# An attention and FFN kernel on eight cores: its weight stream paced at 0.7 items per step, its slot loans closed earlier, its mean matmul one item later and the first FFN unit's inputs fetched ahead

## The chip, the cores and the metric

The kernel runs on all 8 cores of one Trainium2 chip, two dies of four cores. Each core works on one half of the rows of one of four sequences. The metric is the device time of the slowest core in microseconds. Before the change it is 1650.59 us, the median of three runs (1647.57 to 1653.64).

## The reference

x has the shape (4, 4096, 1024). The attention part works with T = 4096 rows, 16 heads, 32 rotary columns and 32 value columns per head:

```python
q = (x @ Wq).reshape(b, t, H, HD).transpose(0, 2, 1, 3)
q = rms_norm(q, q_g)
kv = x @ Wkv
k = rms_norm((kv @ Wk)..., k_g)
v_c = (kv @ Wv)...
scores = einsum('bhtr,bhsr->bhts', q[..., :ROPE], k) / sqrt(HD)
out_c = softmax(causal(scores)) @ v_c
x = _layernorm(x + pad(out_c) @ Wo)
```

The FFN part quantizes: a weight w becomes clip(round(w / mean|w|), -1, 1) times the mean of its absolute values, and an activation is rounded to 127 steps of its row's largest absolute value. With these, x = layernorm(x + down(silu(gate(x)) * up(x))), where INNER is 4096.

## The kernel before, in words

Each core computes 2048 query rows against 4096 key rows, and the FFN for its 2048 rows. The program is written as five queues, one per engine. A queue is filled by Python generators that run in turn: `op` (line 42) appends an instruction with the semaphore values that it waits for. What is appended first to an engine's queue runs first on it, so the order in which the generators are called is the order of the work. Every engine is in order: what waits holds up all behind it.

**Attention** (`attention`, line 803) has four query tiles tc of 512 rows, four head groups gi and 8 tc + 8 key blocks sc: 320 steps, numbered here from 0. Tile 0 has steps 0 to 31, tile 1 32 to 95, tile 2 96 to 191, tile 3 192 to 319. A step has four score matmuls (line 820), two exps on ScalarE (line 833), and for the block two steps back four matmuls each for the denominator (775) and the values (786). Diagonal blocks are masked on GpSimd (841, 846). After a head group, `chain` (756) divides on VectorE.

**Projections** (`projections`, 610) make queries, keys and values from x tiles c5 = 2 to 7 in pieces, one per attention step, until step 90.

**Layernorm** (`wo_ln1`, 697): behind each query tile four row tiles go through the output projection (707), layernorm and row quantization. They are put in two pieces per step; tiles 0 to 3 in steps 35 to 46, 4 to 7 in 98 to 110, 8 to 11 in 194 to 206, 12 to 15 behind attention.

**The weight stream** (`stream_step`, 327) takes one item per call from the list `order`: for each of the three FFN weights 16 sums (slices of |w|, in turn on VectorE, line 349, and ScalarE, line 353), then the mean by a matmul with ones (361), then 16 quantizations on VectorE (375, 378) with a store to `scr_w`. Of the weights 0 and 2 the last three slices stay in their slots ("keep"). `stream_prefetch` (313) issues a slice's load on SP as soon as a slot is free. A slot is one of `fw`: slots 0 to 2 for good; 8, 10 and 12 lent by x tile 4's keys, values and queries, 9 and 11 by tile 6's (`lent`, 237). `end_loan(c5)` (397) stops new loads into the slots lent by tile c5, `take_back(c5)` (404) is called where the tile's projections begin and runs stream items until its slots are empty.

The main loop (1196) advances by one part of attention, calls a piece of the projections, adds 0.55 items per step (0.65 once the projections are done, 0.2 per part with the FFN on), and runs that many stream items. When all sums and kept slices are done (`n_main`), the FFN starts.

**The FFN** (`ffn`, 1140) has eight units of 256 rows. A unit has an up part (`up`, 946; 256 matmuls at 965, with Tanh on ScalarE, 978, and products on VectorE, 984 and 996), a quantization (1037, 1040) with transposes through DMA, and a down part (`down`, 1063; 128 matmuls at 1088). `prologue` (921) issues the two transposes of a unit's inputs and four small VectorE operations for its scale factors. `load_w` (900) loads weight slices into four buffers, which lie on slots 5 and 6. A down part does not begin while layernorm pieces wait. Beside attention an FFN advances by about seven matmuls per step; what is left then runs alone. Behind attention the units alternate between two sets of buffers.

Names in the trace: `ps_w`, `ps_sc`, `ps_den`, `ps_pv` are PSUM banks, `R` and `S` the large SBUF regions in which slots, weight buffers and FFN tiles lie, `qb` the quantized slice, `PT` the exps.

## Time and profile before

| | |
|---|---|
| median of three runs | 1650.59 us |
| profiled execution, its own time | 1655.67 us |
| its span on the slowest core (core 4) | 1654.1 us |
| spans of the eight cores | 1630.3 to 1654.1 us |
| TensorE matmul busy | 1290.8 us (78%), 7456 instructions |
| VectorE busy | 823.5 us (50%) |
| ScalarE busy | 816.1 us (49%) |
| GpSimd busy | 315.0 us (19%) |
| DMA | 283.07 MB, mean 171 GB/s |

Times in the trace count from the first instruction of the core. Attention begins at 93 us and its last matmul ends at 1178 us. A wait is idle time of an engine right before an instruction, with what ended it. Idle time costs something only where the end of the kernel hangs on that engine.

### The profile page before, as it was taken

The page shows a single profiled execution, that of the slowest core. Times are in us where ns is not written, and L with a number is a line of the kernel's source. Part 1 is how long each engine was busy: PE and PEld are TensorE (multiplying, and loading weights), DVE is VectorE, ACT ScalarE, POOL GpSimd, SP SyncE. Part 2 cuts the span into 40 slices and gives each one's busy share as a digit, 9 for nine tenths or more (in the row PEclk, how much of TensorE's full clock was granted, in tenths as well). Part 3 has the DMA queues.
Part 4 walks back from the last instruction along what each step waited for, and adds up shares of the span by engine and source line. Part 5 has one row for each costly group of instructions (what it writes and reads, how often), then busy time and mean ns, then how long its engine had stood idle before and what let it go on. Part 6 is the DMA issues. An engine that isn't in the chain of part 4 may idle for free.

```text
span 1654.1 us, 22891 instructions; the slowest of 8 cores (1630.3 to 1654.1 us)
## 1 busy us (share of the span) xinstructions
PE 1290.8 (78%) x7456; PEld 442.9 (27%) x7494; DVE 823.5 (50%) x1164; ACT 816.1 (49%) x986; POOL 315.0 (19%) x350
## 2 busy tenths in 40 slices
PE   2676585688676599798788999889859999797966
PEld 0222121122121122222222222222324444343422
DVE  2326785445776477334644243333566672635522
ACT  2576554877777477575465777668300110110100
POOL 1034402023212020502005020410220020302021
PEclk8876686677575699799898999899979999998978
DMA  9894764937687497433425142433367585765645
GB/s 256 259 283 125 216 205 164 235 121 236 190 295 237 158 291 216 118 102 102 139 104 145 60 138 80 103 103 103 102 163 213 179 196 193 169 211 156 188 140 153
DMA packets 146514, 283.07 MB, mean 171 GB/s; under 512 B 91744, under 2 KB 92000, under 8 KB 133088
## 3 DMA queue, kind: packets, MB, share of 16 engines
q1 hardware_dynamic: 144816, 272.70, 54.1%
q0 software_dynamic: 1584, 8.91, 3.4%
q8 instruction: 64, 1.05, 0.3%
q14 instruction: 50, 0.41, 0.1%
HBM read 235.96 MB, written 33.55 MB: 163 GB/s over the span
## 4 chain that ended last, share of the span: by engine, by line
PE 52%; DVE 15%; issue 10%; DMA 9%; ACT 8%; POOL 3%; SPq 2%; DVEq 0%; ACTq 0%; POOLq 0%
PE ps_w L965 13%; PE ps_w L1088 7%; PE ps_sc L820 6%; ACT PT L833 5%; PE ps_sc L965 5%; PE ps_sc L1088 4%; PE ps_den L775 4%; PE ps_pv L786 3%; DMA R<-R 3%; DMA R<-scr_w 2%; DVE S L768 2%; PE ps_w L540 2%; DVE st L683 2%; DVE qb L375 1%; PE ps_w L707 1%
## 5 line engine op out<-in xcount | busy, mean ns | idle before, releaser
L833 ACT ACTIVATE PT<-ps_sc,negM 128x1024 bf16<-128x1024 f32 (+3 forms) x640 | 593.7, 984 | 218.0 <-PE ps_sc L820 214.8
L965 PE MATMUL ps_w<-R,S 128*128 128x512 fp8e4 x1208 | 313.5, 390 | 52.9 <-DMA R<-scr_w 30.1
L820 PE MATMUL ps_sc<-qn,khat 32*128 32x512 bf16 (+3 forms) x1280 | 205.0, 396 | 58.9 <-ACT PT L833 52.7
L1088 PE MATMUL ps_w<-R 128*128 128x512 fp8e4 x448 | 127.5, 416 | 42.7 <-DMA R<-R 39.0
L965 PEld LDWEIGHTS ps_w<-R,S 128*128 128x128 bf16 x1208 | 100.8, 99 | 221.0 <-issue 136.5
L841 POOL TENSOR_TENSOR PT<-PT,tri 128x512 bf16<-128x512 bf16 x64 | 79.5, 1242 | 407.6 <-ACT PT L833 405.8
L978 ACT ACTIVATE R<-ps_w,xsT 128x512 f32<-128x512 f32 x76 | 52.3, 688 | 179.5 <-PE ps_w L965 171.6
L775 PE MATMUL ps_den<-PT,ones 128*32 128x512 bf16 (+3 forms) x1280 | 131.4, 401 | 11.5 <-POOL PT L846 6.8
L965 PE MATMUL ps_sc<-R,S 128*128 128x512 fp8e4 x560 | 127.2, 384 | 8.1 <-DMA R<-scr_w 8.1
L846 POOL TENSOR_SCALAR PT<-PT,hflag_sb 128x512 bf16<-128x512 bf16 x64 | 112.5, 1757 | 103.0 <-ACT PT L833 102.9
L786 PE MATMUL ps_pv<-PT,vtok 128*32 128x512 bf16 (+3 forms) x1280 | 129.8, 396 | 0.0
L984 DVE SCALAR_TENSOR_TENSOR R<-R,ps_w 128x512 f32<-128x512 f32 x76 | 52.1, 686 | 146.6 <-ACT R L978 146.6
L820 PEld LDWEIGHTS ps_sc<-qn,khat 32*128 32x128 bf16 x1280 | 54.1, 93 | 245.5 <-issue 240.9
L686 POOL TENSOR_SCALAR mv<-mv 128x1 f32<-128x1 f32 x32 | 7.1, 223 | 542.5 <-DVE mv L685 542.5
L1040 DVE TENSOR_SCALAR R<-R 128x512 bf16<-128x512 f32 x128 | 62.0, 525 | 74.6 <-POOL R L1037 53.7
L978 ACT ACTIVATE R<-ps_sc,xsT 128x512 f32<-128x512 f32 x35 | 24.0, 687 | 148.9 <-PE ps_sc L965 126.6
L1037 POOL TENSOR_SCALAR R<-R,fs 128x512 f32<-128x512 f32 x96 | 66.5, 704 | 112.5 <-DVE fs L1029 69.5
L965 PEld LDWEIGHTS ps_sc<-R,S 128*128 128x128 bf16 x560 | 55.3, 99 | 76.8 <-issue 13.1
L425 ACT ACTIVATE S<-ps_w 128x512 bf16<-128x512 f32 x48 | 28.7, 597 | 86.5 <-PE ps_w L568 49.7
L996 DVE TENSOR_TENSOR R<-R,ps_w 128x512 f32<-128x512 f32 x67 | 46.0, 686 | 50.0 <-PE ps_w L965 48.1
L1001 DVE TENSOR_REDUCE am<-R 128x1 f32<-128x512 f32 x96 | 65.8, 686 | 9.9
L378 DVE TENSOR_SCALAR qb<-qb 128x2048 fp8e4<-128x2048 int8 x48 | 63.9, 1331 | 8.2 <-DVE qb L375 7.9
(186 smaller groups left out, 1396.6 us busy)
## 6 DMA issues: line engine op xcount, KB each, us to landing
R<-scr_w SPq DMA_DIRECT2D x192, 512.0 KB, 4.5
R<-wffn SPq DMA_DIRECT2D x67, 1024.0 KB, 7.7
scr_w<-qb SPq DMA_DIRECT2D x48, 256.0 KB, 5.9
khat<-wffn SPq DMA_DIRECT2D x10, 1024.0 KB, 10.9
vtok<-wffn SPq DMA_DIRECT2D x9, 1024.0 KB, 13.3
R<-xt POOLq DMA_DIRECT2D x7, 1024.0 KB, 13.7
R<-scr_x SPq DMA_DIRECT2D x12, 512.0 KB, 5.8
y<-R SPq DMA_DIRECT2D x12, 512.0 KB, 7.3
```

The source lines that it names most:

```text
L378: t2 = st["fi"] = dve(lambda e, o=o: e.tensor_scalar(fq[o], fi, 1.0, None, ALU.min, saturate=False), [t, t_fq[o]])
L775: pe(lambda e, j=j: e.matmul(ps_den[32 * j:32 * j + 32, stc:512], ones32[:], PT[pp][:, j * 512 + stc:j * 512 + 512], start=(sc == 0), stop ...
L786: t = pe(lambda e, j=j, h=h: e.matmul(ps_pv[32 * j:32 * j + 32, stc:512], vtok[:, h:h + 32], PT[pp][:, j * 512 + stc:j * 512 + 512], start ...
L820: t = pe(lambda e, j=j, gi=gi, tc=tc, kc=kc, stc=stc: e.matmul(ps_sc[:, j * 512 + stc:j * 512 + 512], khat[32 * j:32 * j + 32, kc:kc + 128 ...
L833: t = act(lambda e, hf=hf, pp=pp, stc=stc: e.activation(PTr[pp][:, 2 * hf:2 * hf + 2, stc:512], PSr[:, 2 * hf:2 * hf + 2, stc:512], AF.Exp ...
L841: t = pool(lambda e, pp=pp, stc=stc: e.tensor_tensor(PTr[pp][:, :, stc:stc + 128], PTr[pp][:, :, stc:stc + 128], tri.rearrange("p (r n) -> ...
L846: t = pool(lambda e, pp=pp, stc=stc: e.tensor_scalar(PTr[pp][:, :, stc:stc + 128], PTr[pp][:, :, stc:stc + 128], hflag[:, 0:1], None, ALU. ...
L965: t = pe(lambda e, c=c, b=b, kw=kk[w], i=i: e.matmul(wring.bufs[b], xqT[u % 2][:, i * 1024 + c * 128:i * 1024 + c * 128 + 128], wbuf[kw][: ...
L978: tt = act(lambda e, k=k, b=b, ti=ti: e.activation(tg[k], wring.bufs[b], AF.Tanh, scale=xsT[:, ti:ti + 1]), [t, t_xs[u], tg_free[k]])
L1001: t_am.append(dve(lambda e: e.tensor_reduce(am[:, p + 8 * i + io:p + 8 * i + io + 1], hh, AX, ALU.max, apply_absolute_value=True), [t3]))
L1037: t1 = pool(lambda e, cs=cs, hh=hh: e.tensor_scalar(hm[hh], hs.h[i][:, cs:cs + 512], fs[:, p + 6 + i:p + 7 + i], MAGIC, ALU.mult, ALU.add) ...
L1088: t = pe(lambda e, c=c, ic=ic, b=b, kw=kw, i=i: e.matmul(wring.bufs[b], hs.hqT[i][:, ic * 128:ic * 128 + 128], wbuf[kw][:, c * 512:(c + 1) ...
```

## The change

It does six things. (1) `projections` calls `end_loan(c5 + 2)` at the sixth piece of an even tile c5 instead of `end_loan(c5 + 1)` at every tile's third: the slots that tiles 4 and 6 lend are closed at steps 13 and 45 instead of 26 and 56. They are taken back at steps 31 and 61 as before. (2) The mean's matmul and the two VectorE operations behind it are a function of their own, `weight_scale`, which runs at the start of the next stream item. (3) A sum is VectorE's when its number divides by 3 (6 of 16) instead of 2 (8 of 16). (4) 0.7 items per step instead of 0.55 and 0.65. (5) `prologue` is split into `fetch` (the transposes) and `factors` (the VectorE operations). (6) `first_fetch` issues unit 0's transposes and its first four weight loads as soon as the projections are done, all main loads are issued and slots 5 and 6 are read; `ffn` then leaves the waits of these buffers as they are.

```diff
+        def weight_scale():
+            a, t2 = st["mean"]
+            st["mean"] = None
+            w = wring.take()
+            t2 = pe(lambda e: e.matmul(
+                wring.bufs[w][:, 0:1], onesf, wsum[:, a:a + 1], start=True, stop=True),
+                [t2, wring.free[w], t_const], True)
+            t2 = dve(lambda e: e.tensor_scalar(
+                swb[:, a:a + 1], wring.bufs[w][:, 0:1], 1.0 / float(INNER * D), 1e-5,
+                ALU.mult, ALU.max), [t2])
+            wring.give(w, t2)
+            st["scl"] = dve(lambda e: e.reciprocal(wscl[:, a:a + 1], swb[:, a:a + 1]), [t2])
...
             if st["item"] >= len(order):
                 return
+            if st["mean"]:
+                weight_scale()
             it = order[st["item"]]
...
-                if b % 2 == 0:
+                if b % 3 == 0:
                     t = dve(lambda e, k=k, n=n: e.tensor_reduce(
...
                 if b == 15:
-                    t2 = dve(lambda e, a=a: e.tensor_reduce(
-                        wsum[:, a:a + 1], wabs[:, 16 * a:16 * a + 16], AX, ALU.add), st["sum"])
...
+                    st["mean"] = (a, dve(lambda e, a=a: e.tensor_reduce(
+                        wsum[:, a:a + 1], wabs[:, 16 * a:16 * a + 16], AX, ALU.add), st["sum"]))
...
-                if n_of[c5] == 3:
-                    end_loan(c5 + 1)
+                if n_of[c5] == 6 and c5 % 2 == 0:
+                    end_loan(c5 + 2)
...
-        def prologue(u):
+        def fetch(u):
...
+            t_in[u] = [t_xqT[0], t_xqT[1]]
+
+        def factors(u):
...
-            t_in[u] = [t_xqT[0], t_xqT[1]]
...
-                prologue(u)
+                fetch(u)
+            if u < 8 and t_in[u] is not None and t_xs[u] is None:
+                factors(u)
             return u < 8 and t_in[u] is not None
+
+        def first_fetch():
+            if (t_in[0] is None and ln_done[0] >= 2 and st["load"] >= n_mainl
+                    and not busy & {5, 6}):
+                for k in range(NW):
+                    w_free[k] = s_free[5 + k // 2]
+                fetch(0)
+                load_w(NW)
...
-            for k in range(NW):
-                w_free[k] = list(t_f0)
+            if not nwl[0]:
+                for k in range(NW):
+                    w_free[k] = list(t_f0)
...
-            items += 0.2 if ffn_on[0] else 0.65 if st["proj"] else 0.55
+            items += 0.2 if ffn_on[0] else 0.7
...
+            if st["proj"] and ffn_it[0] is None:
+                first_fetch()
             if st["item"] >= n_main and st["proj"] and ffn_it[0] is None:
```

Counted in the two programs' orders: the FFN starts behind step 107 instead of 123; stream items done by then are the same. In steps 0 to 106 stand 40 sums and 34 quantizations (kept slices among them) instead of 32 and 32. Unit 0's up part ends at step 144 instead of 160, unit 1's at 202 instead of 218, unit 3's with the last step instead of 92 matmuls behind it. Instructions on each engine are the same in number but for six sums that are ScalarE's instead of VectorE's.

On SyncE's queue, where unit 0's inputs (line 149) and first weight slices (`R<-scr_w`) are issued, between the loads of the stream (`R<-wffn`) and the loads and stores of the layernorm (`xo`, `scr_x`, `scr_xq`), before:

```order
L146 DMA scr_x<-r_t 128x1024
L146 DMA scr_xq<-S 128x1024
L146 DMA r_t<-xo 128x1024
L146 DMA R<-wffn 128x2048
L146 DMA scr_w<-qb 128x512 x2
L146 DMA R<-wffn 128x2048
L146 DMA scr_w<-qb 128x512
L149 DMA_TRANSPOSE S<-scr_xq 128x8x128 x2
L146 DMA R<-scr_w 128x1024 x4
```

and after the change:

```order
L146 DMA R<-wffn 128x2048 x13
L149 DMA_TRANSPOSE S<-scr_xq 128x8x128 x2
L146 DMA R<-scr_w 128x1024 x4
L146 DMA scr_x<-S 128x1024
L146 DMA scr_xq<-S 128x1024
L146 DMA S<-xo 128x1024
```

The fetch has moved from behind the layernorm's tiles 4 to 7 and the first stores of weight 2 to ahead of all of them, right behind the last loads of sums.

On VectorE, around the place where x tile 4 takes its slots back (`qb` is the quantization, `khat`, `vtok`, `qn` and line 527 or 534 the projections, `ps_den` the start of a division), before:

```order
L527 CAST R<-ps_w 128x512
L375 TENSOR_SCALAR qb<-R,wscl 128x2048
L378 TENSOR_SCALAR qb<-qb 128x2048
L375 TENSOR_SCALAR qb<-vtok,wscl 128x2048
L378 TENSOR_SCALAR qb<-qb 128x2048
L575 TENSOR_TENSOR khat<-ps_w,S 128x512
L375 TENSOR_SCALAR qb<-vtok,wscl 128x2048
L378 TENSOR_SCALAR qb<-qb 128x2048
L375 TENSOR_SCALAR qb<-khat,wscl 128x2048
L378 TENSOR_SCALAR qb<-qb 128x2048
L375 TENSOR_SCALAR qb<-khat,wscl 128x2048
L378 TENSOR_SCALAR qb<-qb 128x2048
```

and after the change:

```order
L534 CAST R<-ps_w 128x512
L382 TENSOR_SCALAR qb<-R,wscl 128x2048
L385 TENSOR_SCALAR qb<-qb 128x2048
L582 TENSOR_TENSOR khat<-ps_w,S 128x512
L382 TENSOR_SCALAR qb<-R,wscl 128x2048
L385 TENSOR_SCALAR qb<-qb 128x2048
L382 TENSOR_SCALAR qb<-vtok,wscl 128x2048
L385 TENSOR_SCALAR qb<-qb 128x2048
L771 TENSOR_SCALAR S<-ps_den 128x512
```

Three quantizations stand between line 534 and the division now, where seven stood between line 527 and the division before.

On TensorE, behind the last value matmuls of attention (line 786 or 793), where the output projection of the last four layernorm tiles (707 or 714), the up part (965) and the down part (1088 or 1109) stand, before:

```order
L775 MATMUL ps_den<-PT,ones 32x128 x4
L786 MATMUL ps_pv<-PT,vtok 32x128 x4
L707 MATMUL ps_w<-S 128x512 x4
L965 MATMUL ps_sc<-R,S 128x512 x12
L707 MATMUL ps_sc<-S 128x512 x4
L965 MATMUL ps_sc<-R,S 128x512 x12
L965 MATMUL ps_den<-R,S 128x512 x8
```

and after the change:

```order
L782 MATMUL ps_den<-PT,ones 32x128 x4
L793 MATMUL ps_pv<-PT,vtok 32x128 x4
L714 MATMUL ps_sc<-S 128x512 x4
L1109 MATMUL ps_sc<-R 128x512 x4
L714 MATMUL ps_sc<-S 128x512 x4
L1109 MATMUL ps_sc<-R 128x512 x52
```

The rest of unit 3's up part is gone from behind attention, and its down part follows at once.

## Rows read from the trace of the kernel before

**Rows 1.** Stretches: from:to, length, busy us (instructions) per engine, clock, DMA
```profile
core 4: us, PE busy (x) PEld busy (x) DVE busy (x) ACT busy (x) POOL busy (x), PEclk, DMA share, GB/s
93.50:209.20 115.70, 79.58 (x491) 25.84 (x498) 68.44 (x64) 77.61 (x113) 49.39 (x34) 0.71 0.72 207
...
352.60:405.50 52.90, 43.11 (x251) 13.12 (x254) 31.18 (x32) 41.88 (x57) 13.41 (x9) 0.74 0.66 211
...
495.30:544.00 48.70, 31.36 (x195) 8.44 (x196) 32.14 (x37) 36.41 (x42) 13.76 (x12) 0.55 0.73 226
...
566.00:672.00 106.00, 99.31 (x706) 29.50 (x704) 70.73 (x86) 85.31 (x93) 14.10 (x10) 0.97 0.69 219
...
834.00:1175.00 341.00, 303.46 (x2125) 90.24 (x2122) 120.33 (x191) 236.43 (x258) 68.78 (x73) 0.94 0.35 104
```

**Rows 2.** The exps of line 833 alone, in stretches that begin and end at steps
```profile
core 4: us, ACT busy (x), PEclk, DMA share, GB/s
93.50:495.20 401.70, 186.32 (x214) 0.70 0.68 207
495.35:543.90 48.55, 28.99 (x32) 0.55 0.73 227
544.10:565.80 21.70, 2.02 (x2) 0.50 0.63 178
577.70:621.00 43.30, 28.61 (x33) 1.00 0.90 281
...
734.90:764.30 29.40, 17.12 (x21) 1.00 0.35 113
764.50:834.00 69.50, 30.02 (x30) 0.88 0.35 115
...
352.70:405.40 52.70, 28.68 (x32) 0.74 0.66 211
```

**Rows 3.** Waits until 570 us: who waited for whom, us in total, times, longest
```profile
PE ps_sc L820 <- ACT PT L833: 29.5, 43, 2.2
PE ps_w L965 <- DMA R<-scr_w: 18.1, 1, 18.1
...
PE ps_w L361 <- DVE wsum L358: 15.2, 3, 7.2
ACT R L353 <- DMA R<-wffn: 4.5, 1, 4.5
```

**Rows 4.** TensorE in order of time from 186 us: start, us, what, idle before
```profile
205.37 3.19 PE L540 MATMUL ps_w<-R 128*128 128x512 bf16 x7 [6.29 <-DVE khat L575]
...
219.37 0.62 PE L775 MATMUL ps_den<-PT,ones 128*32 128x512 bf16 x4 [3.52 <-DVE S L764]
```

**Rows 5.** VectorE in order of time, the same stretch: first and last of seven quantizations
```profile
197.71 1.28 DVE L375 TENSOR_SCALAR qb<-R,wscl 128x2048 int8<-128x2048 f32 x1
...
217.40 1.23 DVE L378 TENSOR_SCALAR qb<-qb 128x2048 fp8e4<-128x2048 int8 x1 [0.17 <-DVE qb L375]
```

**Rows 6.** Lines 353 and 349, the sums: ns minimum, median, maximum, first and last start
```profile
L353 ACT ACTIVATE R<-R x15: 1893/1902/1917, 72.1 to 531.9; 128x2048 bf16<-128x2048 f32 x15
L353 ACT ACTIVATION_READ_ACCUMULATOR R<-R x15: 186/193/207, 73.9 to 533.8; 128x1 f32 x15
...
L349 DVE TENSOR_REDUCE wabs<-R x17: 2272/2276/2280, 58.0 to 526.6; 128x1 f32<-128x2048 f32 x17
```

**Rows 7.** DMA issues, 340 to 445 us, then 447 to 500 us: KB, us to landing
```profile
R<-wffn SPq DMA_DIRECT2D x17, 1024.0 KB, 5.4
...
R<-wffn SPq DMA_DIRECT2D x13, 1024.0 KB, 18.3
scr_w<-qb SPq DMA_DIRECT2D x3, 256.0 KB, 21.6
```

**Rows 8.** TensorE in order of time behind the end of attention
```profile
1177.46 0.24 PE L786 MATMUL ps_pv<-PT,vtok 128*32 128x128 bf16 x4
1183.69 1.49 PE L707 MATMUL ps_w<-S 128*128 128x512 bf16 x3 [5.99 <-DVE S L769]
1184.97 3.49 PE L965 MATMUL ps_sc<-R,S 128*128 128x512 fp8e4 x12
...
1205.57 1.89 PE L965 MATMUL ps_pv<-R,S 128*128 128x512 fp8e4 x8
1220.48 5.34 PE L1088 MATMUL ps_w<-R 128*128 128x512 fp8e4 x16 [13.02 <-DMA R<-R]
```

**Rows 9.** Line 965 on TensorE in a stretch behind attention
```profile
1263.70:1319.00 55.30, 55.30 (x257) 1.00 0.61 186
```

More of the change, by code:

```diff
@@ L310, in build_nc @@
         t_fq = [None] * 3
-        st = {"proj": False, "load": 0, "item": 0, "q": 0, "scl": None, "sum": [], "junk": None, "fi": None}
+        st = {"proj": False, "load": 0, "item": 0, "q": 0, "scl": None, "sum": [], "junk": None, "fi": None,
+              "mean": None}
         def stream_prefetch():
```

10 lines of the change are left out of this document (removed).

## Prediction

> **What bounds the kernel now.** I read the stretches first, then the exps per stretch, then the waits of TensorE, and last its rows at three places. No single engine bounds this kernel. In the stretches [rows 1] TensorE, VectorE and ScalarE are each busy 59 to 82% until 544 us, at a granted clock that averages 0.55 to 0.74 (a mix of the 1.2 and 2.4 GHz levels), while from 566 us TensorE is busy about 90% at 0.94 and more. So the early part is a chain of hand-overs between three in-order queues, and the late part is TensorE's own work. What the change does is to begin the FFN's matmuls earlier, in the part where TensorE has room.
>
> A clock for this is the attention step: two exps of line 833 each, so a stretch with 32 exps is 16 steps. By the exps per stretch [rows 2], steps 0 to 106 take 401.7 us (3.75 each); steps 107 to 122, which carry 8 sums and 2 quantizations and no FFN, 48.55 us (3.03 each); step 123 alone 21.7 us; and 16 steps that carry FFN matmuls take 43.3 us (2.71 each). A step with FFN work costs no more than one without. That is the core of the argument: FFN matmuls put into steps 107 to 122 come almost free, and each one is then missing behind the end of attention, where matmuls follow each other at 0.215 us (257 in 55.30 us, [rows 9]).
>
> The waits name three smaller costs [rows 3]. TensorE's first FFN matmul waits 18.1 us for a weight slice, once; the three mean matmuls of line 361 wait 15.2 us together for VectorE, the longest 7.2 us; ScalarE waits 4.5 us for the load of the last sum.
>
> **The change, part by part.** The sum is made against the profiled execution's own time of 1655.7 us (span 1654.1), which lies 5.1 us above the median of 1650.6; I carry the difference over to the median. Steps and items are counted in the two programs' orders.
>
> *Steps 0 to 106.* FFN starts after step 107 instead of 123, so ten items (8 sums, 2 quantizations) move into these steps. In full they are 8 x 2.28 us (a sum on VectorE; on ScalarE it is 1.90 and 0.19) [rows 6] and 2 x 2.5 us (1.28 and 1.23) [rows 5], 23 us. At nothing, if hidden: in the 16 steps from 352.7 us, which carry 8 quantizations and a sum, VectorE is busy 31.18 of 52.90 us [rows 1], and those steps take 3.29 us each, not more than the 3.75 of the mean [rows 2]. What hides them is VectorE's idle time; if it is gone, each costs its length. I take 8 us, nearer the hidden end because of that row. The loan of the slots 8, 10 and 12 now closes at step 13 instead of 26; they are taken back at step 31, and nothing is left in them then. Before, four quantizations are forced there, and VectorE runs seven almost without a break from 197.71 to 218.63 us [rows 5], during which TensorE stands 6.29 and 3.52 us [rows 4]. Bounds 0 and -9.8; I take -7, since these waits are whole and other waits may fill a little. Two of the three mean matmuls lie here: bounds 0 and -8.0 (15.2 less 7.2), I take -5, because behind the next item the reduced sum is long there, but VectorE still has to wait for TensorE. Two more sums of each weight go to ScalarE: six of 2.09 us, 12.5 us, against 13.7 us off VectorE. TensorE waits for ScalarE's exps 43 times, 29.5 us in all [rows 3], so I take +2 between 0 and 12.5. By the Trainium skill (Perfetto Trace Analysis, Identifying the Most-Contended Engine) one relieves the engine with the highest occupancy first. Here that rule speaks against the change, since from 93.5 us ScalarE is busy 77.61 of 115.70 us and VectorE 68.44 [rows 1], and by it the whole 12.5 us would be paid; by the wait row, 2. Together: 8 - 7 - 5 + 2 = -2, bounds -18 and +36.
>
> *Steps 107 to 122.* 48.55 us are replaced by 16 steps with FFN, 43.3 us. The layernorms of tiles 6 and 7 end at steps 107 and 110, so one tile runs beside FFN; its price is (69.5 - 15 x 2.94) / 4 = 6.3 us, from the 15 steps in which four tiles run beside the up matmuls [rows 2]. 43.3 + 6.3 - 48.55 = +1, bounds -5 and +8. The 7.2 us of the third mean matmul and ScalarE's 4.5 us are in the 48.55 and go with them: the last sum's load is now issued ten steps ahead of its use.
>
> *The first fetch.* The two transposes and four weight loads stand on SP at step 98, nine steps (some 27 us) ahead of the first FFN matmul. They wait there for the two sums that last read these buffers, the newer of them recorded in the same step. Behind them on SP stand the stores of layernorm tile 4 and the load for tile 6, which is first read three steps later. Step 123 takes 21.7 us against 2.71 [rows 2]: -19 if nothing of it comes back. At the new start the Tanh still waits for four tiny VectorE operations that wait for everything recorded so far; I take +2, so -17, bounds -19 and 0.
>
> *Steps 124 to 318.* Both programs have the same up and down steps there but for one place: unit 1's up matmuls now end at step 202, and its down part waits until the fourth layernorm is through at 206. Before, all 15 steps from 764.5 us carry both, 69.5 us or 4.63 each; now 11 do, and four carry no FFN. At 3.3 us (near the 3.03 of steps without FFN) that is 51 + 13 against 69.5: -5, bounds -8 and 0.
>
> *Behind the end of attention.* By count, 1756 FFN matmuls stand behind the last score matmul before and 1664 now: 92 fewer, x 0.215 = -19.8. The 92 are the rest of unit 3's up part, the rows from 1184.97 to 1207.46 us [rows 8]. Before, two idle stretches stand one behind the other: 5.99 us for the last attention output and, behind the 92, 13.02 us for the first transposed quantization [rows 8]. Now both waits begin at the same place, so up to 6 us more can go. Against that, the last four layernorms lose the 92 matmuls that covered them and stand beside the down part, whose transposes VectorE feeds; four tiles at 6.3 us are 25 us at the dearest. I take -3 for both, because part of these tiles always stood beside the down part, so -23, bounds -26 and +5.
>
> Sum: -2 + 1 - 17 - 5 - 23 = -46. On the median, 1650.6 - 46 = **1604 us** (1609 for an execution like the profiled one).
>
> **Rivals.** *The early steps are already full* (0.18). VectorE and ScalarE pay the added items in full, 23 us in place of 8, and the moved sums 12.5 in place of 2: 26 us more, 1630 us. For it: steps of 3.75 us with three engines at 60 to 70%, and every VectorE block delays a hand-over. Against it: the 8 quantizations from 352.7 us show no slower steps. By the rule of the Trainium skill named above, the moved sums alone would add 10 us and give 1614 us; no wait row here bears that out. A third of this case is worse still and ends within 0.5% of no change.
>
> *The fetch does not do what it says* (0.09): the transposes or weights are issued early but land late behind seven slices still queued, or the first Tanh waits as long as the matmul did. Then the 17 us stay: 1621 us. For it: between 447 and 500 us a slice took 18.3 us to land [rows 7]. Against it: 27 us of lead.
>
> *The weight stream starves* (0.06, the other side). From step 45 on only three slots turn, and 31 items pass through them until step 90 at one per 1.43 steps, 5.4 us at 3.75 us a step. A sum on ScalarE waits in order, ahead of the exps, so a late slice stops attention itself. A slice that lands in 5.4 us, as between 340 and 445 us [rows 7], and is then worked on for 2.5 us is done well inside the 16 us in which three slots come round. With a landing of L the period is (L + 2.5) / 3; at 19 us each item is 1.8 us late, 55 us in all, and from there on this takes back the whole gain. At 21.6 us, what the stores took in the crowded stretch [rows 7], it is (24.1 / 3 - 5.4) x 31 = 82 us: 1686 us. Against it: the stretch was crowded by five loads issued at once on top of the stream, and DMA's share in steps 64 to 80 is 0.66 [rows 1]; one more item in four makes that about 0.84.
>
> *All covers hold* (0.07): the items are free and the waits merge whole, the lower bounds but for steps 107 to 122: 16 + 2 + 3 + 3 = 24 us more, 1580 us.
>
> **How the numbers follow.** My forecast has 0.60 and reaches from about 1588 to 1622. The rivals have 0.18, 0.09, 0.06 and 0.07. The range 1578 to 1634 takes in the forecast, the failed fetch and two thirds of the full early steps; it leaves out the starved stream, the worst third (0.06) and what lies outside the bounds of the others, some 0.16. A measurement of this kernel can tell about 0.5%, 8 us, from no change. Faster by more: 0.60 + 0.09 + 0.07 + 0.12 = 0.88. Within it: 0.06. Slower: 0.06.
>
> **What would show it.** In the new profile the wait of the first FFN matmul for a weight slice should be under 3 us; the mean matmuls' waits for VectorE together under 4 us; steps 0 to 106 within 385 to 415 us; steps 107 to 122 near 50 us; the last attention matmul some 23 us earlier than the 1177.46 us of before [rows 8]; and from there to the end about 454 us in place of 477. I am wrong if the steps before the FFN grow by over 40 us, if exps or sums wait for slices, or if the time behind the last attention matmul does not shrink.

## The result and the profile after

The changed kernel takes 1640.79 us (median of 9 runs), the kernel before 1649.12 us beside it (9 runs): ratio 0.9945, 95% interval 0.9928 to 0.9962, faster by 0.55%. The forecast was 1604 us. The profiled execution took 1643.48 us, its slowest core (core 6) spans 1641.9 us.

Stages first: the steps as the prediction counted them, by the exps, each value the median of the eight cores in us. Two kernels with the same first 98 steps differ there by 1.5 us at most. The time is the median of all runs of that kernel, the ratios leave out runs in which one die shows a lower granted clock and a longer span, and where only one other run is to be had, the time is that run's (*).

| run | 0–97 | 98–106 | 107–123 | 124–190 | 191–205 | 206–319 | behind | time |
|---|---|---|---|---|---|---|---|---|
| before | 374.2 | 29.2 | 63.7 | 197.8 | 69.3 | 340.8 | 473.1 | 1649.1 |
| **after** | 385.4 | 32.3 | 71.9 | 200.6 | 58.2 | 343.9 | 451.0 | 1640.8 |
| e1 pace back | 383.6 | 43.3 | 47.2 | 203.5 | 66.3 | 332.8 | 482.9 | 1661.4 |
| e2 loans back | 380.0 | 49.9 | 68.8 | 196.8 | 45.0 | 343.9 | 450.7 | 1634.3 |
| e3 start held | 386.4 | 32.0 | 69.1 | 194.3 | 60.2 | 351.2 | 452.8 | 1645.6 |
| e4 factors early | 385.6 | 32.1 | 69.7 | 200.0 | 58.4 | 344.4 | 449.2 | 1643.1 |
| e5 start late | 385.8 | 32.2 | 76.3 | 194.0 | 68.9 | 339.4 | 469.6 | 1664.3 |
| e6 no fetch | 385.6 | 32.0 | 83.4 | 199.7 | 58.1 | 344.5 | 451.1 | 1655.0 |
| e7 mean back | 382.8 | 34.2 | 71.5 | 199.7 | 58.1 | 344.3 | 449.8 | 1641.2 |
| e8 sums back | 381.7 | 30.1 | 72.4 | 200.3 | 58.4 | 344.1 | 449.3 | 1640.1 |
| e9 late, paused | 385.7 | 32.0 | 53.5 | 194.2 | 68.5 | 338.9 | 468.7 | 1639.9* |
| e10 loans, sums, factors | 381.1 | 51.2 | 67.7 | 197.1 | 41.7 | 344.2 | 451.9 | 1636.4 |
| e11 only fetch | 373.4 | 29.1 | 46.1 | 202.8 | 68.9 | 338.6 | 474.1 | 1640.2 |
| **e12 clear start, rate 8** | 381.6 | 27.9 | 64.8 | 201.9 | 46.3 | 356.6 | 425.8 | 1601.8 |
| e13 only pace | 383.2 | 61.8 | 68.6 | 197.8 | 45.0 | 343.8 | 449.1 | 1650.8* |
| e14 only loans | 377.0 | 42.4 | 43.9 | 208.4 | 66.2 | 331.8 | 484.5 | 1658.3* |
| e15 only sums | 387.1 | 30.6 | 63.1 | 197.7 | 66.3 | 339.0 | 473.4 | 1658.2* |
| e16 clear start, rate 7 | 380.4 | 27.5 | 64.8 | 199.5 | 64.6 | 336.7 | 455.9 | 1634.6 |
| e17 clear start, rate 9 | 381.9 | 27.9 | 68.2 | 229.1 | 70.5 | 401.1 | 349.3 | 1634.0 |

After against before: steps 0 to 106 +14.3, steps 107 to 123 +8.2, steps 124 to 319 -5.2, behind attention -22.1. By the sums, the late half came as forecast, the early half did not.

**Steps 107 to 123.** In order of time on TensorE, after the change:

```profile
511.04 1.89 PE L986 MATMUL ps_w<-R,S 128*128 128x512 fp8e4 x4
...
515.15 1.04 PE L714 MATMUL ps_w<-S 128*128 128x512 bf16 x4
527.13 1.87 PE L714 MATMUL ps_w<-S 128*128 128x512 bf16 x4 [10.95 <-DVE R L1005]
...
540.85 1.87 PE L986 MATMUL ps_w<-R,S 128*128 128x512 fp8e4 x4 [5.35 <-DVE R L1017]
```

The first FFN matmul (line 986) waits for no weight any more: the 18.1 us of [rows 3] are gone. But tile 7's output projection (714) then waits 10.95 us, and a later FFN matmul 5.35 us. VectorE at that time:

```profile
515.32 0.81 DVE L727 TENSOR_SCALAR S<-S,mv 128x1024 f32<-128x1024 f32 x1 [1.20 <-POOL mv L696]
...
519.89 1.28 DVE L382 TENSOR_SCALAR qb<-R,wscl 128x2048 int8<-128x2048 f32 x1
521.35 1.23 DVE L385 TENSOR_SCALAR qb<-qb 128x2048 fp8e4<-128x2048 int8 x1 [0.17 <-DVE qb L382]
...
523.90 0.23 DVE L946 TENSOR_SCALAR xsC<-xsC,swgu 128x2 f32<-128x2 f32 x1
526.30 0.69 DVE L1005 SCALAR_TENSOR_TENSOR R<-R,ps_w 128x512 f32<-128x512 f32 x1 [2.17 <-ACT R L999]
...
535.46 0.81 DVE L727 TENSOR_SCALAR r_t<-r_t,mv 128x1024 f32<-128x1024 f32 x1 [1.19 <-POOL mv L696]
...
540.03 0.68 DVE L1017 TENSOR_TENSOR R<-R,ps_w 128x512 f32<-128x512 f32 x1
```

and ScalarE:

```profile
524.21 1.28 ACT L999 ACT_TABLE_LOAD   x1 [8.52 <-DVE xsC L946]
525.50 0.69 ACT L999 ACTIVATE R<-ps_w,xsT 128x512 f32<-128x512 f32 x1
531.27 2.12 ACT L840 ACTIVATE PT<-ps_sc,negM 128x1024 bf16<-128x1024 f32 x2 [5.09 <-PE ps_sc L827]
```

VectorE runs tile 6's layernorm (from line 690), a kept quantization, and only then the small operations for the factors (the last is 946). The Tanh waits 8.52 us for them, the silu product (1005) for the Tanh, and TensorE's next write into the PSUM ring for the product. Tile 7's chain (to 540) repeats it. Two in-order queues hand the two banks of the ring back and forth while a layernorm stands between.

**Steps 0 to 106.** The waits that were to go are gone: the mean matmul (333) no longer waits for `wsum` (15.2 us in [rows 3]). But a new wait has come in steps 98 to 106:

```profile
505.91 1.02 PE L714 MATMUL ps_w<-S 128*128 128x512 bf16 x4 [2.05 <-DVE swb L336]
```

The bank of the third mean matmul comes free only when VectorE, behind a layernorm tile, has read it (336). On the other cores this is up to 4.5 us, by the median 3.3, and steps 98 to 106 grew by 3.1.

Loads held up little: one sum on VectorE waits 5.1 us for its slice. The issues in 340 to 445 us, then in 447 to 510 us, against 5.4 and 18.3 us in [rows 7]:

```profile
R<-wffn SPq DMA_DIRECT2D x20, 1024.0 KB, 7.9
...
R<-wffn SPq DMA_DIRECT2D x11, 1024.0 KB, 10.8
```

So why longer? First, TensorE waits longer for ScalarE's exps. Steps 0 to 106 on the slowest cores, before and then after:

```profile
PE ps_sc L820 <- ACT PT L833: 21.1, 36, 2.2
...
PE ps_sc L827 <- ACT PT L840: 31.6, 36, 2.2
```

In steps 0 to 97, by the medians of the cores, 14.2 us of this wait became 27.6. It is 21.2 with the moved sums alone (e15) and 20.0 with the pace alone (e13), so the two together account for most of the growth. ScalarE, in whose queue the exps stand, does 23 sums in these steps instead of 13; VectorE does 13 as before.

Second, TensorE's own matmuls take longer. Steps 0 to 97 and, in the second row of each, steps 45 to 63, in the stretch view (columns as in [rows 1]), before:

```profile
93.46:466.22 372.76, 261.17 (x1509) 78.34 (x1532) 223.52 (x228) 257.48 (x342) 105.60 (x76) 0.69 0.67 201
276.74:352.61 75.87, 49.03 (x285) 14.07 (x287) 33.45 (x34) 54.68 (x75) 16.79 (x15) 0.65 0.58 152
```

and after:

```profile
92.40:477.24 384.84, 276.76 (x1540) 78.98 (x1538) 224.78 (x228) 274.74 (x362) 109.08 (x76) 0.66 0.73 222
278.93:361.57 82.64, 58.26 (x292) 15.05 (x289) 39.79 (x45) 56.71 (x77) 19.26 (x15) 0.53 0.71 196
```

In the first rows ScalarE's busy time grows by 17.3 us and VectorE's by 1.3, which is the ten sums. In steps 45 to 63 TensorE is idle 26.8 us before (75.87 - 49.03) and 24.4 after: there the waits did not grow. Its matmuls did, by 9.2 us (6.4 by the medians of the cores), at a granted clock of 0.53 instead of 0.65. The same score matmuls show the place, before:

```profile
308.37 0.61 PE L820 MATMUL ps_sc<-qn,khat 32*128 32x512 bf16 x2
308.90 0.54 PE L775 MATMUL ps_den<-PT,ones 128*32 128x512 bf16 x4
309.37 0.39 PE L820 MATMUL ps_sc<-qn,khat 32*128 32x512 bf16 x2
...
319.59 0.60 PE L820 MATMUL ps_sc<-qn,khat 32*128 32x512 bf16 x2
```

and after:

```profile
310.79 0.61 PE L827 MATMUL ps_sc<-qn,khat 32*128 32x512 bf16 x2
...
313.51 0.61 PE L827 MATMUL ps_sc<-qn,khat 32*128 32x512 bf16 x2
```

0.39 us is the 2.4 GHz level, 0.61 the 1.2. Before, TensorE went up at 309 us, behind work without a break from 306 us, and stayed up for 10 us. After, it worked without a break from 308.6 to 315.7 us too and stayed at 1.2 GHz until about 356 us. By the Trainium skill (TensorE: Matmul & The Clock Gate, HAM oscillation) long gaps between bursts put the engine back on the lower clock and each burst starts there; the idle time in steps 45 to 63 is no larger after than before, and from 308 us on the longest gap is 1.6 us after and 2.1 before, so that sentence alone does not give this difference. Over steps 0 to 97, by the medians of the cores, the 11.2 us are 5.6 more of busy TensorE (271.4 to 277.0) and 5.4 more of idle: 13.4 came with the exps, and the 8.0 for the mean went.

**Behind attention**, against [rows 8]:

```profile
1192.54 0.30 PE L782 MATMUL ps_den<-PT,ones 128*32 128x128 bf16 x4 [6.45 <-POOL PT L853]
1192.60 0.34 PE L793 MATMUL ps_pv<-PT,vtok 128*32 128x128 bf16 x4
1198.55 1.87 PE L714 MATMUL ps_sc<-S 128*128 128x512 bf16 x4 [5.61 <-DVE S L776]
...
1203.51 6.21 PE L1109 MATMUL ps_sc<-R 128*128 128x512 fp8e4 x28
1213.48 5.30 PE L1109 MATMUL ps_sc<-R 128*128 128x512 fp8e4 x16 [3.76 <-DMA R<-R]
```

Unit 3's up rows are gone, the 13.02 us wait for a transposed quantization is 3.76, and from the last attention matmul to the end it is 449 us (1641.9 - 1192.6) instead of 477. One wait is new: the last mask of attention (853, GpSimd) stands in its queue behind unit 3's first quantizations (1058, from 1187.25 to 1190.42 us), since unit 3's up part now ends with the last step. TensorE waits 6.45 us for it on every core, where it waited 1.29. The table counts behind attention from the last exp, so this wait is in its 451.0; from the last attention matmul the medians fall by 27.2 us, not 22.1.

### The profile page after: what moved, and what is told of

It is laid out like the page before. It is cut to its first block, busy times and chain, and to the rows that moved or that the text cites. A ratio compares the mean times of both kernels' runs of the same rounds, so it can differ in the third digit from the quotient of the medians.

```text
span 1641.9 us, 22928 instructions; the slowest of 8 cores (1625.1 to 1641.9 us)
## 1 busy us (share of the span) xinstructions
PE 1302.4 (79%) x7494; PEld 438.3 (27%) x7494; DVE 806.2 (49%) x1158; ACT 824.7 (50%) x998; POOL 317.9 (19%) x350
## 4 chain that ended last, share of the span: by engine, by line
PE 51%; DVE 18%; issue 11%; ACT 8%; DMA 7%; POOL 3%; SPq 1%; DVEq 1%; ACTq 0%; POOLq 0%
PE ps_w L986 14%; PE ps_w L1109 6%; PE ps_sc L827 6%; ACT PT L840 5%; PE ps_den L782 4%; PE ps_sc L986 4%; PE ps_pv L793 3%; PE ps_sc L1109 3%; DVE S L775 3%; DMA R<-scr_w 2%; PE ps_w L547 2%; DVE st L690 2%; DMA R<-R 2%; DVE qb L382 2%; PE ps_w L714 2%
## 5 line engine op out<-in xcount | busy, mean ns | idle before, releaser
L986 PE MATMUL ps_w<-R,S 128*128 128x512 fp8e4 x1280 | 336.1, 393 | 34.0 <-DVE R L1005 20.3
L827 PE MATMUL ps_sc<-qn,khat 32*128 32x512 bf16 (+3 forms) x1280 | 200.4, 397 | 63.5 <-ACT PT L840 58.7
L986 PEld LDWEIGHTS ps_w<-R,S 128*128 128x128 bf16 x1280 | 106.4, 99 | 210.2 <-issue 121.0
L782 PE MATMUL ps_den<-PT,ones 128*32 128x512 bf16 (+3 forms) x1280 | 131.7, 402 | 18.4 <-DVE S L771 10.3
L1109 PE MATMUL ps_w<-R 128*128 128x512 fp8e4 x416 | 114.2, 401 | 14.1 <-DMA R<-R 11.2
L986 PE MATMUL ps_sc<-R,S 128*128 128x512 fp8e4 x512 | 116.3, 386 | 8.8 <-DMA R<-scr_w 8.7
L1109 PE MATMUL ps_sc<-R 128*128 128x512 fp8e4 x320 | 75.3, 396 | 25.3 <-DMA R<-R 25.3
L1058 POOL TENSOR_SCALAR R<-R,fs 128x512 f32<-128x512 f32 x96 | 67.5, 714 | 107.8 <-DVE R L1061 68.6
L1061 DVE TENSOR_SCALAR R<-R 128x512 bf16<-128x512 f32 x128 | 57.6, 491 | 55.5 <-DMA R<-R 34.5
L1017 DVE TENSOR_TENSOR R<-R,ps_w 128x512 f32<-128x512 f32 x72 | 49.4, 686 | 61.4 <-PE ps_w L986 59.7
L385 DVE TENSOR_SCALAR qb<-qb 128x2048 fp8e4<-128x2048 int8 x48 | 67.2, 1401 | 8.7 <-DVE qb L382 8.1
```

The lines of the kernel that those rows point to most:

```text
L385: t2 = st["fi"] = dve(lambda e, o=o: e.tensor_scalar(fq[o], fi, 1.0, None, ALU.min, saturate=False), [t, t_fq[o]])
L782: pe(lambda e, j=j: e.matmul(ps_den[32 * j:32 * j + 32, stc:512], ones32[:], PT[pp][:, j * 512 + stc:j * 512 + 512], start=(sc == 0), stop ...
L827: t = pe(lambda e, j=j, gi=gi, tc=tc, kc=kc, stc=stc: e.matmul(ps_sc[:, j * 512 + stc:j * 512 + 512], khat[32 * j:32 * j + 32, kc:kc + 128 ...
L986: t = pe(lambda e, c=c, b=b, kw=kk[w], i=i: e.matmul(wring.bufs[b], xqT[u % 2][:, i * 1024 + c * 128:i * 1024 + c * 128 + 128], wbuf[kw][: ...
L1058: t1 = pool(lambda e, cs=cs, hh=hh: e.tensor_scalar(hm[hh], hs.h[i][:, cs:cs + 512], fs[:, p + 6 + i:p + 7 + i], MAGIC, ALU.mult, ALU.add) ...
L1109: t = pe(lambda e, c=c, ic=ic, b=b, kw=kw, i=i: e.matmul(wring.bufs[b], hs.hqT[i][:, ic * 128:ic * 128 + 128], wbuf[kw][:, c * 512:(c + 1) ...
```

## Experiments

The theory: FFN work that starts beside a layernorm queues behind it on VectorE (collision). Rivals are named in each expectation. All but three (e13 to e15) are edits of the changed kernel.

**One part undone.** e1: the old pace; e2: the old end of the loans.

```diff
-            items += 0.2 if ffn_on[0] else 0.7
+            items += 0.2 if ffn_on[0] else 0.65 if st["proj"] else 0.55
```

> The changed kernel with the old pace of items (0.55, then 0.65) and all else as changed. The FFN then starts behind step 129, with no layernorm pieces near, and 136 more FFN matmuls stand behind attention (29 us). Theory 'pace and collision' (the items at 0.7 per step cost the early steps 15 us, and the FFN's start among the layernorm pieces of tiles 6 and 7 costs 22 us): steps 0 to 106 fall from 417 us to 400 to 405, no stall over 5 us at the first FFN matmuls, and the time is 1641 - 15 - 22 + 29 = 1633 us. Rival 'start-up' (the first Tanh and product cost 20 us wherever the FFN starts): a stall of 20 us at step 129, 1655 us. Rival 'loans' (closing the slots early is what slowed the early steps): steps 0 to 106 stay at 415 us or more.

Measured 1661.41 us, ratio 1.0066 (1.0046 to 1.0087). The FFN starts behind step 129 there, so steps 107 to 123 carry none of it (47.2 us) and 44 more matmuls than before stand at the end. Steps 0 to 97 stay at 383.6 although fifteen items fewer lie in them: the pace alone is not what makes them long. Steps 0 to 106 (426.9 us) are the rival 'loans'; the time is above the two that were forecast.

```diff
-                if n_of[c5] == 6 and c5 % 2 == 0:
-                    end_loan(c5 + 2)
+                if n_of[c5] == 3:
+                    end_loan(c5 + 1)
```

> The changed kernel with the slots closed as before (third piece of each tile, one tile ahead) and all else as changed. More items are then forced where tiles 4 and 6 take their slots back, and the FFN starts behind step 100, with all four layernorm tiles still to come. Theory 'pace and collision': the forced items cost steps 16 to 45 some 10 us over the 132 of the changed kernel, and the start collides with four tiles instead of two, so steps 98 to 111 take 15 us longer or more: 1655 us or more. Rival 'start-up': the start costs the same 22 us as at step 107, and the time stays within 5 us of 1641. Rival 'loans': steps 0 to 97 get shorter by 10 us.

Measured 1634.28 us, 0.9903 (0.9882 to 0.9925), faster than the change. Steps 0 to 97 lose 5.4 us, so the forced quantizations did no harm. Most of the rest is in steps 191 to 205: 45.0 instead of 58.2. The FFN started behind step 100, unit 1's up part ended as tiles 8 to 11 came (step 194), and four layernorms ran alone. The price is a start inside tiles 4 to 7 (98 to 106: 49.9; steps 98 to 111 took 11.9 us longer, not the 15 of the theory). None of the three forecasts holds: the gain in steps 191 to 205 was in none of them.

**The start.** e3 holds it until no layernorm piece waits (step 110), e4 records the factor operations with the fetch, e6 leaves the fetch out.

```diff
-            if st["item"] >= n_main and st["proj"] and ffn_it[0] is None:
+            if (st["item"] >= n_main and st["proj"] and ffn_it[0] is None
+                    and not wo_pend):
```

> The changed kernel, but the FFN starts only when no layernorm pieces of tiles 4 to 7 wait, behind step 110 instead of 107; 4 more FFN matmuls stand behind attention (1 us). Theory 'collision' (the first Tanh, product and quantization of unit 0 stand on VectorE's queue behind the layernorm of tiles 6 and 7 and hold both PSUM banks that the output projection needs too): steps 107 to 111 fall from 36 us to 14 to 18, the wait of line 714 for line 1005 (10.95 us) is gone, and the time is 1641 - 20 = 1620 us. Rival 'start-up': the stall of 20 us moves with the start, 1642 us.

Measured 1645.64 us, 0.9967 (0.9952 to 0.9982): the theory's 1620 is missed, the time is near the rival's. The pieces were issued, but tile 7's VectorE chain was still running, and TensorE still waited 10.53 us for the product (1005).

```diff
                 fetch(0)
                 load_w(NW)
+                t_f0.append((cV, cV.v))
+                unit_scale()
+                factors(0)
...
```

> The changed kernel with unit 0's five small VectorE operations for its scale factors recorded with the first fetch at step 98 instead of at the FFN's start. The first Tanh then need not wait the 8.5 us for line 946. Theory 'collision': the product behind the Tanh still stands behind the layernorm of tile 6 on VectorE, so the bank is given back only some 3 to 4 us earlier (1637 us), and the stall of line 714 for line 1005 stays at 6 us or more. Rival 'factors' (the Tanh's wait for the factors alone makes the stall): it falls by 9 us or more, below 1632 us.

Measured 1643.14 us, 0.9943 (0.9914 to 0.9973); steps 107 to 123 2.2 us less. The wait for the product stays at 8.6 us, as the theory had it: the factors are a small part.

```diff
-            if st["proj"] and ffn_it[0] is None:
-                first_fetch()
```

> The change without the early fetch: the first unit's inputs and weights are asked for at step 107, when the FFN starts. Theory (the fetch takes the 17 to 19 us wait for weights away as forecast, and the collision with the layernorm gives most of it back): TensorE waits about 17 us for the weights, in that time VectorE finishes tile 6 and most of tile 7, so the later waits for VectorE (10.95 and 5.35 us) shrink to under 5 us together; steps 107 to 124 take 70 to 80 us and the time is 1641 to 1650 us. Rival (fetch and collision are independent): the 17 us come on top, steps 107 to 124 take 88 us or more, and the time is 1656 us or more.

Measured 1655.02 us, 1.0012 (0.9987 to 1.0036); steps 107 to 123 83.4 us. Between the two forecasts. On TensorE's waits, 440 to 620 us:

```profile
PE ps_w L986 <- DMA R<-scr_w: 21.3, 1, 21.3
...
PE ps_w L986 <- DVE R L1017: 6.3, 1, 6.3
...
PE ps_w L986 <- DVE R L1005: 3.9, 1, 3.9
```

The weight wait came back whole, part of the layernorm ran under it: here the fetch is worth 11.5 us.

**A start well behind the layernorm.** e5 starts when eight parts of attention have passed since the last piece. The expectations call a part half a step; while no FFN runs it is a whole one, so this is step 117.

```diff
...
+            clear = 0 if wo_pend else clear + 1
...
-            if st["item"] >= n_main and st["proj"] and ffn_it[0] is None:
+            if (st["item"] >= n_main and st["proj"] and ffn_it[0] is None
+                    and clear >= 8):
```

> The change with one edit: the first FFN unit starts 8 halves of a step after the last layernorm item, at step 117 instead of 107; 52 more FFN matmuls are left behind the end of attention (about +11 us there, at 0.215 us each). Collision theory (the FFN's first Tanh, silu product and quantization queue behind the layernorm and quantization of tiles 6 and 7 on VectorE): steps 107 to 117 then go at the 2.9 us a step that steps 107 to 112 took before the change, steps 117 to 124 at about 2.9, so steps 107 to 124 take about 50 us instead of 72, TensorE's waits of 10.95 and 5.35 us for VectorE are gone, and the time is 1625 to 1634 us. Rival (an FFN start costs what it costs wherever it is put: ring, factors, first quantizations): steps 107 to 124 stay above 64 us, a wait of 8 us or more follows step 117, and the time is 1650 us or more.

Measured 1664.30 us, 1.0095 (1.0064 to 1.0126): the rival's numbers, but not its reason. VectorE in order of time:

```profile
544.35 1.29 DVE L382 TENSOR_SCALAR qb<-R,wscl 128x2048 int8<-128x2048 f32 x1 [4.82 <-DMA R<-wffn]
...
557.66 1.29 DVE L382 TENSOR_SCALAR qb<-R,wscl 128x2048 int8<-128x2048 f32 x1 [2.67 <-DMA R<-wffn]
...
561.74 0.23 DVE L946 TENSOR_SCALAR xsC<-xsC,swgu 128x2 f32<-128x2 f32 x1
564.14 0.69 DVE L1005 SCALAR_TENSOR_TENSOR R<-R,ps_w 128x512 f32<-128x512 f32 x1 [2.17 <-ACT R L999]
```

and TensorE:

```profile
564.98 1.87 PE L986 MATMUL ps_w<-R,S 128*128 128x512 fp8e4 x4 [22.44 <-DVE R L1005]
```

The edit had let the quantizations of the third weight run on at 0.7 per step; they waited for their loads, and the factors stood behind them. e9 slows the items once the FFN's are dealt:

```diff
-            items += 0.2 if ffn_on[0] else 0.7
+            items += 0.2 if ffn_on[0] or st["item"] >= n_main else 0.7
```

> The late start of the first FFN unit (step 117) again, now with the weight stream's items slowed to 0.2 per step as soon as the last one that the FFN needs is dealt. In the run before it, eight quantizations of the third matrix were dealt at 0.7 per step ahead of the start, each waited for its own load in VectorE's order (9.6 us and 8.4 us in the chain of waits), and the FFN's factors stood behind them: TensorE waited 22.4 us. Collision theory: with these out of the way steps 107 to 124 take 48 to 54 us instead of the change's 72, no wait of TensorE for VectorE over 5 us stands behind step 117, and the time is 1630 to 1643 us (52 more matmuls at the end, +11, and the later units shifted by ten steps, +7 in the run held by three). Rival (the start costs what it costs): steps 107 to 124 stay above 64 us and the time is 1650 us or more.

Steps 107 to 123 take 53.5 us, 22.8 less than in e5 by this edit alone and 18.4 less than in the change. TensorE's waits for the two products in 440 to 620 us are now:

```profile
PE ps_w L986 <- DVE R L1017: 4.5, 2, 3.6
PE ps_w L986 <- DVE R L1005: 1.9, 1, 1.9
```

In the change these waits are 10.9, 5.4 and 3.9 us. So about 14 of the 18.4 us are shown to be the collision: the products late behind what stands in VectorE's queue. The rest is not taken apart; ten steps of FFN matmuls also leave this stretch, and starts at steps 110 (e3) and 112 (e16) lie between: 69.1 and 64.8 us. The time is 1639.87 us (*), that of the change: the gain comes back in steps 191 to 205 (+10.3) and behind attention (+17.7).

**The fetch alone**, in the kernel before (the change with pace, loans, sums and mean matmul undone):

> The kernel before with the early fetch alone: pace, loans, sums and mean matmul as before; the fetch comes with step 110, the FFN starts behind step 123 as before, when the layernorm items of tiles 4 to 7 are 13 steps old. Theory (the fetch is worth the wait for the weights, 17 to 19 us, wherever the start meets no layernorm): steps 112 to 124 take 29 to 33 us instead of 49, everything else stands as before, and the time is 1631 to 1637 us, as fast as the change or faster. Rival (something else that was hidden by the wait for weights ends next: the first Tanh, the factors, a kept quantization): steps 112 to 124 take 38 us or more, or 124 to 162 grows by 6 or more, and the time is 1641 to 1650 us.

Measured 1640.16 us, 0.9914 (0.9882 to 0.9947). Steps 112 to 123 fall from 49.2 to 31.5 us, as the theory had it. But steps 124 to 161 grow by 6.0, as the rival had it (5.0 over steps 124 to 190); VectorE has a kept quantization ahead of the factors there. The time lies between the two forecasts. This part alone brings what the whole change brings.

**The early steps.** e7 undoes the deferral, e8 the sums (`b % 2`), e10 loans, sums and factors; e13, e14 and e15 put one part each into the kernel before.

```diff
                     st["sum"] = []
+                    weight_scale()
```

> The change with the mean matmul queued in the same item as the last sum, as before. Theory (the deferral removes three waits of TensorE worth about 5 us as forecast, and costs nothing): steps 0 to 107 take 5 us more than the 399 us of the change, and the time is about 1646 us. Rival (the deferral only moves the wait: the quantizations and their VectorE work start later and run into the score and projection work): steps 0 to 107 take the same or up to 8 us less, and the time is 1633 to 1641 us.

1641.17 us, 0.9921 (0.9897 to 0.9946); steps 0 to 106 417.0 instead of 417.7 us: the rival. Put back, the mean matmuls wait 3.4 us for `wsum` (once, in step 102), not the 8.0 us that steps 0 to 106 had before, and the wait of line 714 for line 336 (3.3 us) is gone. In the change the deferral only moved a wait.

> The change with every second sum on VectorE, as before (8 of 16 instead of 6). Theory (two sums of a weight are about neutral, as forecast, +2 us at most): steps 0 to 107 within 3 us of the change, time 1638 to 1643 us. Rival (ScalarE bounds the early steps, and the sums moved to it are the loss there): steps 16 to 56 take 5 to 10 us less than the change's 186 us, time 1630 to 1636 us.

1640.11 us, 0.9923 (0.9893 to 0.9954); steps 0 to 106 5.9 us less, steps 16 to 55 4.8 (181.6 for 186.4): between the two. TensorE's wait for the exps in steps 0 to 97 is 20.0 us instead of 27.6.

> The change with three parts altered together: the loans end as before, every second sum is on VectorE as before, and unit 0's factors are computed with the early fetch. Theory (the three add up): steps 0 to 98 take 374 to 378 us (the change 385; 5 less by the loans, 3 to 5 by the sums), the start loses 3 us by the factors, and against the run with the old loans alone (1634 us) the time is 1625 to 1630 us. Rival (loans and sums give back the same few us, VectorE being the bound once ScalarE has no more of the sums): steps 0 to 98 stay at 380 us and the time is 1632 to 1637 us.

1636.43 us, 0.9914 (0.9873 to 0.9956); steps 0 to 97 381.1: the rival, the parts do not add up.

> The kernel before with 0.7 items per step and nothing else; the FFN starts behind step 100 instead of 123, in the middle of the layernorm of tiles 4 to 7, with its weights asked for only then. Theory (the moved items cost their VectorE and ScalarE time in the early steps, +8 us as the prediction's term had it): steps 0 to 98 take 380 to 383 us (before 374). Rival (the items fit into idle time there, and the early loss comes from loans and sums): 372 to 377 us. In both, steps 98 to 124 take 130 us or more (the old-loans run with the fetch took 118), since the weights' wait of 17 us comes back.

Steps 0 to 97 383.2 us (+9.0), steps 98 to 123 130.4: the theory. Fourteen sums move into steps 0 to 97 here, seven on each engine, where the change moves ten.

> The kernel before with the loans ended half an x tile ahead and nothing else; no item is dealt out of turn at steps 31 and 61 any more, and the FFN starts behind step 129 instead of 123, with 1800 instead of 1756 matmuls left (+9 us at the end). Theory from the prediction (the items dealt at once at the end of a loan cost 7 us): steps 0 to 98 take 365 to 369 us (before 374). Rival from the runs (undoing the loans gained 5 us): 377 to 381 us.

377.0 us (+2.8), although five items fewer lie there: the rival at its edge; the forecast's gain is not there.

> The kernel before with two of 16 sums moved from VectorE to ScalarE and nothing else. Theory from the prediction (+2 us at most): steps 0 to 98 take 372 to 376 us (before 374). Rival (ScalarE bounds there and the sums moved to it bring 3 us or more): 377 us or more.

387.1 us (+12.9): the rival. Only three of the six moved sums lie in these steps, 6.3 us of ScalarE. Its row for steps 0 to 97 on core 4:

```profile
89.81:478.23 388.42, 282.32 (x1534) 79.71 (x1532) 217.90 (x225) 263.19 (x349) 105.03 (x76) 0.65 0.64 190
```

By the medians 8.4 of the 12.9 us are TensorE's own matmuls (271.4 to 279.8 us busy), at a granted clock of 0.65 instead of 0.68; the wait for the exps grew by 7.0.

**A version that beats both.** e12 takes the change with the old loans and sums, the early factors, the paused items, a start three parts (whole steps, as in e5) behind the last piece and 8 matmuls a step; e16 and e17 differ from it in the rate alone. The other parts are not taken apart.

```diff
-        RATE = 7.0
+        RATE = 8.0
```

> A try at a version that beats both: loans and sums as before, the first unit's factors early, the first unit's start 3 halves of a step behind the last layernorm item (step 112), the items slowed to 0.2 once the FFN's are dealt, and 8 FFN matmuls per step in place of 7, so that unit 1's upper part ends before the layernorm of tiles 8 to 11 (steps 194 to 206) although it starts 12 steps later than in the run with the old loans. Theory: steps 98 to 112 take 44 to 48 us, steps 107 to 124 under 58 us, 191 to 206 45 us, and what the higher rate adds to steps 124 to 319 (one matmul of 0.215 us a step, some 40 us) comes off the end, where 1572 instead of 1664 matmuls are left (20 us) and the attention's own idle time takes the rest: 1610 to 1628 us. Rival (TensorE is full in steps 124 to 319 and VectorE with it, so that a higher rate only lengthens the steps and brings new waits): 1632 us or more.

1601.84 us, 0.9676 (0.9618 to 0.9734): 3.2% faster than before and faster than the theory had it. Against e10, which starts at step 100: steps 98 to 123 92.7 instead of 118.9 us, attention's rest 604.8 for 583.0, the end 425.8 for 451.9. Steps 107 to 123 are not the 58 forecast but 64.8; the end gained more.

> The 1602 us version with the rate put back from 8 to 7 matmuls a step: the first unit starts behind step 112, clear of the layernorm of tiles 4 to 7, but unit 1's upper part is still at work in steps 194 to 206, and 1680 instead of 1572 matmuls are left. Theory (the clear start brings about 20 us, and unit 1's upper part meeting tiles 8 to 11 gives 15 to 20 us back): steps 98 to 124 take 88 to 94 us, 191 to 206 take 58 to 69, and the time is 1622 to 1634 us. Rival (the start alone is what makes it fast, the rate only moves matmuls from the end to the steps): 191 to 206 take 50 us or less and the time is 1600 to 1612 us.

1634.57 us, 0.9919 (0.9891 to 0.9948). Steps 98 to 123 92.3, as at rate 8; steps 191 to 205 64.6 for 46.3; the end 30.1 us longer (108 matmuls, 23.2). The theory, 0.6 us outside its time. The rate pays most, 18.3 us, by where unit 1's up part ends; of the 30.1 us at the end 19.9 stand in steps 206 to 319 instead.

> The 1602 us version with 9 matmuls a step: 1280 instead of 1572 are left behind attention (63 us less there at 0.215 us each), unit 1's upper part ends at step 187 and its down part at 201, and unit 2's upper part begins in the layernorm of tiles 8 to 11. Theory (the gain came from units that keep clear of the layernorm, and TensorE is full from step 124 on): what is moved costs as much as it saves, steps 191 to 220 grow by 15 us or more against the 99 us of the rate of 8, and the time is 1598 to 1615 us. Rival (TensorE still has idle time beside attention that the rate fills): the end falls by 55 us or more, steps 124 to 319 grow by less than 45 us, and the time is 1575 to 1592 us.

1634.02 us, 0.9862 (0.9819 to 0.9906). The end falls by 76.5 us, steps 124 to 319 grow by 95.9, 37.2 of it in steps 191 to 219. The theory in kind, worse in size and in time; its largest waits on TensorE from 700 us:

```profile
PE ps_w L995 <- DVE R L1014: 26.3, 7, 4.7
PE ps_w L1118 <- DMA R<-R: 21.7, 8, 5.1
```

At rate 8 the first of these, the wait for the silu product, was 13.3 us in 5, the second 34.0 in 8. What lengthens the steps beyond 191 to 219 stays open.

## Why the prediction was wrong

The sum was -46; by the table the stages give -2 before the steps, +14.3, +8.2, -5.2 and -22.1, so about -7, and the medians differ by 8.3.

- **Steps 0 to 106, -2: wrong by 16.** Within the bounds, far from the value taken. The step that failed: the moved items were priced on VectorE, in whose idle time they hide, and the moved sums at the short end of the wait for exps. Both fell on ScalarE (23 sums for 13 in steps 0 to 97), and TensorE's wait for the exps rose by 13.4 us. Term by term: the ten moved items at +8 are borne out one way only, +9.0 for fourteen sums alone, 1.8 back when undone in the change. The forced quantizations at -7 fall: the loans alone cost 2.8, and undoing them gains 5.4. The mean's waits at -5 fall: undoing the deferral takes 0.7 less. The moved sums at +2 fall: 12.9 alone, 5.9 when undone in the change. By the Trainium skill (Perfetto Trace Analysis, Identifying the Most-Contended Engine) the engine with the highest occupancy is the one to relieve. The trace agrees: ScalarE, busy longer than VectorE here, got the sums, and the steps grew. That the 12.9 us come near the 12.5 of that rival is luck, for only three of the six sums lie in these steps, and 8.4 us are TensorE's matmuls at the lower clock. The rival "the early steps are already full" had the right sign and place (+26 against the forecast; it was 16). No term had the granted clock: waits were priced at their length and matmuls at a fixed one.
- **Steps 107 to 122, +1, and the first fetch, -17: wrong by 24.** About 6 of the 24 are the baseline: the 48.55 us are the slowest core's, the median of the cores is 42.5. The fetch worked: no weight wait, under the 3 us named, and alone it gives 17.6 in these steps (5.0 of it come back behind them). The step that failed is the price of one layernorm tile beside FFN, "6.3 us", taken from a stretch where the FFN was long running; a start ten steps later, clear of the layernorm and with paused items, takes 18.4 less (e9). The two us for the first Tanh's wait were 8.52. Half of the rival "the fetch does not do what it says" came true: the Tanh waited in place of the matmul.
- **Steps 124 to 318, -5:** -5.2, by luck: steps 191 to 205, where the -5 was placed, gained 11.1; the rest lost 5.9.
- **Behind attention, -23:** -22.1; the 449 us fit the 454. Here too a wait that no term had, 5.2 us more for the last mask, stands against a larger gain.
- **The signs named:** mean waits and weight wait as said; steps 0 to 106 at 417.7 missed 385 to 415; steps 107 to 122 took 64.9 and not 50; the last attention matmul came 15 us later, not 23 earlier, by the early loss, the start and the last mask; one sum did wait for its slice, which was named as a sign of being wrong.
- **The weight stream** did not starve: 7.9 and 10.8 us to landing, one wait of 5.1 us on VectorE.

Open: why the clock rose at 309 us before and not behind the same kind of work after.

## What to carry to other kernels

Price a wait that is moved by what will stand in the in-order queue at its new place: a fetch that came early saved 17.6 us in its steps (5.0 came back behind them) where its consumer started clear of the layernorm and 11.5 where it did not, and a start (e9) and an up part (e12 against e16) that kept clear of a layernorm burst on VectorE took 18 us less each in their steps, though e9 as a whole gained nothing. Before work is moved, count on which engine it lands and who waits for that engine: here the ten moved sums all landed on ScalarE, ahead of the exps. When a tuned order is changed, compare TensorE's busy time for the same matmuls as well as its waits: the granted clock fell too. Change one part at a time, since parts of 9, 3 and 13 us alone made 11 together.

## What the runs showed of the hardware

The granted clock moves with small shifts in the order of work: in steps 45 to 63 it is 0.57 to 0.65 on the cores before and 0.53 on seven of eight after (0.55 on the other), at the same idle time of TensorE (medians 24.1 and 24.4 us), and some 290 matmuls take 6.4 us longer. The first Tanh costs a table load of 1.28 us on ScalarE, inside TensorE's wait; later turns between exps and Tanh show none (two such loads stand in the whole program).
